# A four-layer kernel: the last two steps of the mixture layer in an order of their own, and minus-max rows moved between query transfers

## What was changed

The loop over the mixture's steps ends after step 7 (the former step 7 keeps its place); what steps 8 and 9 did is written out for each engine in another order. The value products of batch 0 leave step 7 for step 8. The maxima in these steps become eight groups in place of twelve, and four groups more are placed later, where the last slot of a unit that ends a group may hold one up to unit 11. On the DMA queue, the store and the load of the minus-max rows of tiles 0 and 1 stand at separate places between the transfers of batch 1's keys and queries. The first loads of expert weights wait until the scores of unit 3 are made. In the last regular step, tile 7's statistics and residual stand ahead of the low half of tile 6's weighted rows.

```diff
-        for s in range(STEPS_B):
+        for s in range(TT):
             small_tiles += [("TB", s - 1)] if 0 <= s - 1 < TT else []
...
+        small_tiles += [("TB", TT - 1), ("r", TT - 1), ("TC", TT - 2), ("H", TT - 1), ("TC", TT - 1)]
...
-        proj_at[7, 0] = [proj[0][5]]
+        proj_at[TT, 0] = [proj[0][5]]
...
-        places = [((TT, i), 2) for i in range(1, 5)] + [((TT + 1, 0), 2), ((TT + 1, 1), 2)]
+        places = [((TT, i), 1) for i in (1, 2, 3)] + [((TT + 1, 0), 2), ((TT + 1, 1), 3)]
...
-        places += [(("u", u, i), 1 if i < 4 else 0 if ends(u) else 1) for u in range(NU) for i in range(UP)]
+        places += [(("u", u, i), 0 if i == 4 and ends(u) and u >= 12 else 1) for u in range(NU) for i in range(UP)]
...
+                        if b and n in (0, 3):
+                            minus_max_out(n // 3)
+                        if b and n in (1, 4):
+                            minus_max_in(n // 4)
                         if n:
                             qk_load(mine[n - 1])
-                        if n == 2 and b:
-                            minus_max_rows(1)
                     qk_load(mine[-1])
-                    if b == 0:
-                        minus_max_rows(0)
...
             rings_p[1].wait_full(pool, ("v", 1))
+            ring_sc.wait_full(pool, (3, 1))
...
+                if s == TT - 1:
+                    deviation("A", "y", TT - 1, EPS * WSCALE ** 2)
                 if has_a:
+                    hw_high(a)
...
+            deviation("B", "x", TT - 1, EPS)
+            deviation("B", "y", TT - 2, EPS * WSCALE ** 2)
+            for key in proj_at[TT, 0]:
+                take_projection(key)
+            t_high("B", TT - 1, ring_s, ("TB", TT - 1))
+            deviation("C", "x", TT - 2, EPS)
+            router(TT - 1)
+            t_high("C", TT - 2, ring_s, ("TC", TT - 2))
+            hw_high(TT - 1)
+            deviation("B", "y", TT - 1, EPS * WSCALE ** 2)
+            deviation("C", "x", TT - 1, EPS)
+            t_high("C", TT - 1, ring_s, ("TC", TT - 1))
...
+                if s == TT - 1:
+                    ring_d.wait_full(dve, s)
+                    moments("A", "y", s, ring_d.at(s))
+                    residual("A", s, ring_d.at(s), ring_d.free(s))
                 if has_a:
+                    hw_low(a)
...
+            t = TT - 1
+            ring_d.wait_read(dve, t)
+            moments("B", "x", t, X[:, t, :])
+            ring_b.wait_full(dve, t - 1)
+            moments("B", "y", t - 1, ring_b.at(t - 1))
+            ln_in("B", t, XN_B, ring_s, lambda i: ("TB", i))
+            residual("B", t - 1, ring_b.at(t - 1), ring_b.free(t - 1))
+            row_maxima((TT, 1))
+            t_low("B", t, ring_s, ("TB", t))
+            ring_b.wait_read(dve, t - 1)
+            moments("C", "x", t - 1, X[:, t - 1, :])
+            offset("A", t)
+            ln_in("C", t - 1, XN_C, ring_s, lambda i: ("TC", i))
+            sparsemax(t)
+            t_low("C", t - 1, ring_s, ("TC", t - 1))
+            hw_low(t)
+            row_maxima((TT, 2))
+            offset("B", t - 1)
+            row_maxima((TT, 3))
+            ring_b.wait_full(dve, t)
+            moments("B", "y", t, ring_b.at(t))
+            residual("B", t, ring_b.at(t), ring_b.free(t))
+            ring_b.wait_read(dve, t)
+            moments("C", "x", t, X[:, t, :])
+            ln_in("C", t, XN_C, ring_s, lambda i: ("TC", i))
+            offset("B", t)
+            row_maxima((TT + 1, 0))
+            t_low("C", t, ring_s, ("TC", t))
+            row_maxima((TT + 1, 1))
...
+            hidden(TT - 2)
+            project_all(proj_at[TT, 0])
+            transposed("B", TT - 1, XN_B)
+            maxima((TT, 1))
+            router(TT - 1)
+            base(TT - 1, range(0, 1))
+            transposed("C", TT - 2, XN_C)
+            base(TT - 1, range(1, 3))
+            hw_transpose(TT - 1)
+            base(TT - 1, range(3, KC))
+            maxima((TT, 2))
+            hidden(TT - 1)
+            maxima((TT, 3))
+            maxima((TT + 1, 0))
+            transposed("C", TT - 1, XN_C)
+            maxima((TT + 1, 1))
+            for place in [(TT, 1), (TT, 2), (TT, 3), (TT + 1, 0), (TT + 1, 1)]:
+                max_transposes(place)
```

More of the change, by code:

```diff
@@ L544, in minus_max_rows, with minus_max_out @@
             def minus_max_rows(tt):
+                minus_max_out(tt)
+                minus_max_in(tt)
+            def minus_max_out(tt):
                 tile = slice(P * tt, P * tt + P)
@@ L547, in minus_max_rows, with minus_max_in @@
                 sp.dma_start(m_dram[:, tile], MROW[0:HEADS]).then_inc(S("m_out"), 16)
+            def minus_max_in(tt):
+                tile = slice(P * tt, P * tt + P)
                 sp.wait_ge(S("m_out"), 16 * (tt + 1))
@@ L827, in minus_max_all, with router, hw_high @@
                     minus_max(tt)
-            for s in range(STEPS_B):
+            def router(a):
+                ring_s.wait_full(act, ("r", a))
+                if a >= 2:
+                    act.wait_ge(S("hw"), a - 1)
+                nc.scalar.activation(RSB[:, a % 2, :], ring_s.at(("r", a))[:, 0:RN], ACT.Copy,
+                                     scale=1 / WSCALE).then_inc(ring_s.free(("r", a)), 1)
+            def hw_high(a):
+                ring_s.wait_full(act, ("H", a))
+                if a >= 2:
+                    ring_b.wait_full(act, a - 2)
+                high(HWT[:, a % 2, 0:P], ring_s.at(("H", a))[:, 0:P], 1.0, S("hw_high"))
+            for s in range(TT):
                 a, c = s - 1, s - 2
@@ L851, in _ @@
                 if has_a:
[L852 to L856, removed]
+                    router(a)
                 for i in (2, 3):
@@ L868, in _ @@
                 minus_max_all((s, 4))
+            deviation("B", "x", TT - 1, EPS)
[11 more added lines that the diff above has]
+            for place in [(TT, 1), (TT, 2), (TT, 3), (TT + 1, 0), (TT + 1, 1)]:
+                minus_max_all(place)
             for i, key in enumerate(proj[1]):
@@ L1224, in _, with hw_low @@
             V.memset(V1[:, :, HD + 1:32], 0.0).then_inc(S("v1_ones"), 1)
-            for s in range(STEPS_B):
+            def hw_low(a):
+                dve.wait_ge(S("hw_high"), a + 1)
+                low(HWT[:, a % 2, P:2 * P], ring_s.at(("H", a))[:, 0:P], 1.0, HWT[:, a % 2, 0:P], ring_s.free(("H", a)))
+            for s in range(TT):
                 a, c = s - 1, s - 2
@@ L1264, in _ @@
                     row_maxima((s, i))
+                if s == TT - 1:
+                    ring_d.wait_full(dve, s)
+                    moments("A", "y", s, ring_d.at(s))
+                    residual("A", s, ring_d.at(s), ring_d.free(s))
                 if has_a:
-                    dve.wait_ge(S("hw_high"), a + 1)
-                    low(HWT[:, a % 2, P:2 * P], ring_s.at(("H", a))[:, 0:P], 1.0, HWT[:, a % 2, 0:P], ring_s.free(("H", a)))
+                    hw_low(a)
                 split_projections(proj_at.get((s, 4), []))
                 row_maxima((s, 4))
+            t = TT - 1
[27 more added lines that the diff above has]
+            row_maxima((TT + 1, 1))
             for i, key in enumerate(proj[1]):
@@ L1653, in _, with hidden, router, base @@
             ring_lora.wait_all_free(pe)
-            for s in range(STEPS_B):
+            def hidden(c):
+                ring_s.wait_read(pe, ("H", c))
+                hi, lo = HWT[:, c % 2, 0:P], HWT[:, c % 2, P:2 * P]
+                mm(ring_b.at(c), hi, LBW[0], start=False, stop=False)
+                mm(ring_b.at(c), hi, LBW[1], start=False, stop=False)
+                mm(ring_b.at(c), lo, LBW[0], start=False, stop=True).then_inc(ring_b.full(c), 1)
+            def router(a):
+                if a == 0:
+                    pe.wait_ge(S("piece"), NW)
+                ring_s.wait_read(pe, ("TB", a))
+                ring_s.wait_free(pe, ("r", a))
+                tile = slice(P * a, P * a + P)
+                product(ring_s.at(("r", a))[:, 0:RN], [halves(XT, k, tile) for k in range(KC)],
+                        [halves(RW, k, slice(0, RN)) for k in range(KC)]).then_inc(ring_s.full(("r", a)), 1)
+            def base(a, ks):
+                tile = slice(P * a, P * a + P)
+                if ks[0] == 0:
+                    ring_b.wait_free(pe, a)
+                for k in ks:
+                    for x, w in ((0, 0), (0, 1), (1, 0)):
+                        mm(ring_b.at(a), XT[x][:, k, tile], BW[w][:, k, :], start=(k + x + w == 0), stop=False)
+                if ks[-1] == KC - 1:
+                    mm(ring_b.at(a), ONES, BB, start=False, stop=False)
+            def hw_transpose(a):
+                pe.wait_ge(S("hw"), a + 1)
+                ring_s.wait_free(pe, ("H", a))
+                nc.tensor.transpose(ring_s.at(("H", a))[:, 0:P], HWF[:, a % 2, :], IDF).then_inc(ring_s.full(("H", a)), 1)
+            def transposed(w, t, xn):
+                pe.wait_ge(S(w + "xn"), t + 1)
```

(14 more changed lines are left out.)

## The program it belongs to

```python
x = x + ln(L0_attn(ln(x)))   # quantized projections, gated MLP and its down product      ("A")
x = x + ln(L0_ffn(ln(x)))    # the mixture layer                                          ("B")
x = x + ln(L1_attn(ln(x)))   # 32 heads, one shared key and value head, causal, softmax   ("C")
x = x + ln(L1_ffn(ln(x)))    # top 2 of 8 experts                                         ("D")

def L0_ffn(x):                                   # mixture
    base_out = x @ W_base.T + b_base
    weights = sparsemax(x @ W_router.T + b_router)
    h = einsum('bsd,edr->bser', x, lora_A)
    return base_out + einsum('bser,bse,ero->bso', h, weights, lora_B)

def L1_attn(x):
    q, k, v = split(x @ Wqkv)
    scores = einsum('bhqd,bkd->bhqk', q, k) * scale + alibi      # causal
    return (softmax(scores) @ v) @ Wo
```

## Baseline

| | us |
|---|---|
| median of 3 runs | 782.27 |
| the profiled execution: its own time | 783.9 |
| its span in the trace | 782.1 |
| TensorE matmuls busy | 723.2 (92%) |
| VectorE busy | 599.1 (77%) |
| ScalarE busy | 429.2 (55%) |
| mean granted TensorE clock | 0.979 |

### Profiler output for the unedited kernel

One profiled execution on the slowest core, in us unless ns is written; L12 is line 12 of the kernel. 1 busy time (PEld: TensorE's weight loads), 2 busy tenths in 40 slices (PEclk: granted clock), 3 DMA queues, 4 the chain that ended last, 5 costly groups with the idle time before them and its releaser, 6 DMA issues.

```text
span 782.1 us, 10579 instructions
## 1 busy us (share of the span) xinstructions
PE 723.2 (92%) x4046; PEld 347.0 (44%) x4046; DVE 599.1 (77%) x1073; ACT 429.2 (55%) x589; POOL 14.2 (2%) x34
## 2 busy tenths in 40 slices
PE   0578999999999999999779999999999999999996
PEld 0333444444444455554455445444234444444442
DVE  7989989999987656654678897989458668766866
ACT  6989999999996411211111455656954233322422
POOL 1120000000000000000000000000000000000000
PEclk9989999999999999999978999999999999999998
DMA  9772222321451402005304821210410000000000
GB/s 320 214 205 84 102 68 67 95 82 54 107 177 56 148 1 30 1 3 124 42 1 77 200 28 69 96 56 0 150 67 1 1 14 14 15 0 14 15 14 27
DMA packets 23241, 55.59 MB, mean 71 GB/s; under 512 B 4456, under 2 KB 11944, under 8 KB 21048
## 3 DMA queue, kind: packets, MB, share of 16 engines
q1 hardware_dynamic: 21304, 43.51, 19.9%
q0 software_dynamic: 1888, 11.42, 4.6%
HBM read 49.38 MB, written 5.54 MB: 70 GB/s over the span
## 4 chain that ended last, share of the span: by engine, by line
PE 82%; ACT 8%; DVE 8%; issue 1%; DMA 1%; DVEq 0%; ACTq 0%
PE psum L1442 46%; PE psum L1667 9%; ACT arena L701 5%; PE psum L1625 4%; PE psum L1749 4%; PE psum L1589 4%; PE psum L1734 4%; PE psum L1709 3%; PE psum L1433 2%; ACT arena L898 2%; DVE arena L1216 2%; PE psum L1626 2%; PE psum L1736 2%; ACT arena L687 1%; PE psum L1471 1%
## 5 line engine op out<-in xcount | busy, mean ns | idle before, releaser
L1442 PE MATMUL psum<-arena 128*128 128x512 f16 (+3 forms) x1984 | 383.7, 352 | 1.6 <-DVE arena L994 1.6
L1442 PEld LDWEIGHTS psum<-arena 128*128 128x128 f16 x1984 | 178.3, 98 | 201.2 <-DVE arena L1029 2.0
L701 ACT ACTIVATE arena<-arena 128x1024 f32<-128x1024 f32 x174 | 171.6, 1058 | 5.5 <-DVE arena L1012 5.3
L1216 DVE TENSOR_REDUCE arena<-psum 128x1 f32<-128x512 f32 (+3 forms) x176 | 104.5, 636 | 18.6 <-PE psum L1626 17.2
L898 ACT ACTIVATE arena<-psum 128x1024 f32<-128x1024 f32 x80 | 79.9, 1027 | 50.7 <-PE psum L1736 26.6
L687 ACT ACTIVATE arena<-psum 128x512 f16<-128x512 f32 (+1 forms) x74 | 39.8, 566 | 119.0 <-PE psum L1433 54.4
L994 DVE SCALAR_TENSOR_TENSOR arena<-psum,arena 128x512 f16<-128x512 f32 (+1 forms) x74 | 46.1, 643 | 69.9 <-ACT arena L687 69.9
L939 ACT ACTIVATE arena<-arena 128x512 f32<-128x512 f32 x64 | 45.4, 720 | 60.1 <-DVE arena L1363 60.0
L687 ACT ACTIVATE arena<-arena 128x1024 f16<-128x1024 f32 (+3 forms) x80 | 69.5, 900 | 9.1 <-DVE arena L1151 4.8
L1667 PE MATMUL psum<-arena 128*128 128x512 f16 (+1 forms) x370 | 74.0, 351 | 0.0
L1625 PE MATMUL psum<-arena 80*128 80x128 f16 (+3 forms) x256 | 69.4, 310 | 1.8 <-DVE arena L1291 0.9
(11 more groups left out here) (105 smaller groups left out, 665.6 us busy)
## 6 DMA issues: line engine op xcount, KB each, us to landing
arena<-in_w_e POOLq DMA_DIRECT2D x8, 1024.0 KB, 5.3
arena<-in_codes_gu SPq DMA_DIRECT2D x14, 512.0 KB, 5.0
arena<-in_codes_attn SPq DMA_DIRECT2D x8, 512.0 KB, 9.9
arena<-in_x SPq DMA_DIRECT2D x4, 1024.0 KB, 7.6
arena<-q_half SPq DMA_DIRECT2D x32, 128.0 KB, 4.5
arena<-in_codes_down SPq DMA_DIRECT2D x7, 512.0 KB, 4.9
arena<-in_scales_down SPq DMA_DIRECT2D x14, 256.0 KB
q_half<-arena SPq DMA_DIRECT2D x16, 128.0 KB, 1.8
```

The source lines that it names most:

```text
L701: nc.scalar.activation(WB[n % 8], WB[n % 8], ACT.Prelu, bias=bias, scale=scale, alpha=slope).then_inc(S("line"), 1)
L1216: V.tensor_reduce(MX[:, tt, h:h + g], ring.at(key)[:, 0:g * w].rearrange("p (g w) -> p g w", g=g), AX_X, ALU.max).then_inc(ring.free(key), 1)
L1442: ins = mm(dst, l, r, start=(i == 0), stop=(i == len(pairs) - 1))
```

## Forecast, written ahead of the run

TensorE was taken as the engine of nearly the whole chain from 409 us on. Start 6.2 us earlier, less 1.4 to 2.4 us for four moved groups, net 4.3 us faster: 778.0 us, between 774.2 and 781.5.

## On the chip

New time over old: 0.9949, so faster.

The changed kernel takes 779.4 us (median of 6 runs, 776.6 to 780.12) where the kernel before takes 782.66 us in the same sessions: ratio 0.9949, 95% interval 0.9929 to 0.9969. (The ratio and its interval are taken over all runs; the two medians alone would give 0.9958.) It is faster by some half a per cent. The profiled execution took 779.07 us, its span is 777.3 us, 4.8 us under that of before. The profiled execution of the kernel before, 783.9 us, lies 1.2 us above that kernel's median, so the traces show about 1.6 us more of a gain than the medians, which lie 3.3 us apart.

What follows compares the result with a forecast made beforehand.

Steps and rivals of the forecast that it cites:

- Projection starts 6.2 us earlier, and that reaches the end almost whole: Before the second half's projections: start moves from 408.94 to near 402.7 us, 6.2 us earlier, reaching the end almost whole.
- the net of 4.3 us: Whole kernel: 6.2 us of earlier start less 1.4 to 2.4 us for four moved groups, 4.3 us faster.
- The walk through VectorE's new list: Steps eight and nine: VectorE's new order walked with old durations, tile 7's transposes near 385 us, projection near 402.7.
- The change lets tile 7 overtake: Steps eight and nine: tile 7's residual and statistics run beside tile 6's base product; projection starts 6.2 us earlier.
- The four groups as a pure payment of 1.4 to 2.4 us: Row-maximum groups moved from steps eight and nine to nearly full later stretches: 0.35 to 0.6 us each, 1.4 to 2.4 in all.
- The value products in the idle stretch, about 1.2 us: Value products (1.35 us in step seven) fill the first idle stretch; tile 7's down product ends about 1.2 us earlier.
- The low clock again ahead of the last transposes: TensorE still idles some 4 us ahead of the last transposes, so the low clock is expected again (0.7 and 0.8 granted before).
- The rival way, seven microseconds of work doubled: Low clock from 384 us until well into projection doubles some 7 us of work: about 783.5 us; no separate chance given.
- The split of the store and the load is off the path: DMA queue: splitting the minus-max store and load frees the queue, but off the path; no size given.

Runs made afterwards that it cites:

- the kernel with three changed lines: Kernel before with the eight-group placement (two lines) and batch 0's value products in step eight (one line), old order and old queue: 778.43 us, ratio 0.9944.

## Review

### Why the prediction was right in its time and wrong in its reason

The main cause of the measured gain is the placement of the row maxima: four groups, and the turning (the transpose) of tile 0's maxima with them, leave steps eight and nine. Put alone into the kernel before, with the old order of the layer norms, the placement took it from 783.34 us in that session to 780.23 us (ratio 0.9959, 0.9945 to 0.9974) and its span from 782.1 to 778.7 us, 3.4 of the whole change's 4.8 us. With one line more, the value products in step eight, the old order took 778.43 us (0.9944, 0.9932 to 0.9957), where the whole change has 0.9949 (0.9929 to 0.9969); the value products alone gave 0.9991 (0.9980 to 1.0001). Taken out of the whole change, the two parts weigh nearly alike: with twelve groups put back it has 0.9971 (0.9961 to 0.9980), with the products back in step seven 0.9968 (0.9956 to 0.9979). What singles out the placement is what each does alone, in the old order.

- **Projection starts 6.2 us earlier, and that reaches the end almost whole.** Measured 5.46 us, of which 4.82 are left behind the units. The mechanism of the sum, a stretch in which TensorE waits for VectorE ahead of one in which TensorE is nearly full, was right. That the net of 4.3 us came close is in part luck: the start was 0.7 us shorter than forecast and the payment 0.6 to 1.6 us smaller, two errors that offset each other. Between the medians the gain was 3.3 us.
- **The walk through VectorE's new list.** First transposes near 385 us, router near 387.7, last transposes near 399.4, projection near 402.7; measured 384.89, 387.40, 399.53 and 403.48. Walking the list with old durations was good to 0.8 us.
- **"The change lets tile 7 overtake" as the source of the 6.2 us: this step failed.** The list that was walked held eight groups for twelve, so the walk counted order, value products and placement together, and the argument gave it all to the order and the products. The whole change with twelve groups put back started projection only at 407.26 us, 1.68 us earlier than before, and took 0.9971 of the time before; the placement alone started it at 405.81, 3.13 us earlier.
- **The four groups as a pure payment of 1.4 to 2.4 us: mis-sized, and one-sided.** In the attention units they cost 0.78 us: from the units' first exponential to the first deviation behind them every profiled kernel with the new placement takes 144.79 us and every one with the old placement 144.00 or 144.01 us, in either order. Where they were taken away they had cost far more: 4.18 us up to the first exponential, with the placement changed alone. A group there is eight small matmuls and a reduction of 0.69 us that stand in line between a tile's transposes and the product that needs them. With one group fewer ahead of it the router started 0.91 us earlier in the old order (391.41 for 392.32); with one more in the new order it started 1.37 us later (388.77 for 387.40), a part of which is the lower clock, which had set in sooner there (small matmuls 0.31 us for 0.22). And with the old placement the turning of tile 0's maxima ended step nine: in the kernel before TensorE waited 0.82 us for VectorE, then came 0.37 us of transpose and 0.21 us of issue ahead of projection. Some 1.05 of the 4.18 us came within the projection, where the clock was back in the second batch (1.05 us) and not after three (1.44, 1.48 and 1.45 us).
- **The value products in the idle stretch, about 1.2 us.** With the placement they gave 0.8 us of span (778.7 to 777.9); in the whole change, taking them back made the last transposes start 2.65 us later, of which 0.6 us was there before step eight, 1.2 us is the products and 0.8 us came while the first transposes and what follows ran at the lower clock (1.12 us for four, not 0.66). That the products hold the clock up is not shown: with them in place and twelve groups it fell during the first transposes too (0.77 us). Alone in the kernel before, the profile moved 1.5 us and the median 0.5 us, ratio 0.9991 (0.9980 to 1.0001), which is not clear of no difference.
- **The new order of the layer norms by itself.** Its share is not resolved. Against the old order with the same placement and products, it brings the last transposes 3.04 us earlier, but the last place then holds three groups, whose matmuls ran at the lower clock (0.31 us each for 0.22) and whose third waited for VectorE: from last transposes to projection 3.95 us instead of 2.33 (3.50 in the changed kernel with the DMA queue's old order, where the clock fell a little later). At the first exponential 0.60 us are left, and the times overlap. With twelve groups it may be worth up to 0.2% (0.9971 for order and products together, 0.9991 for products alone).
- **The low clock again ahead of the last transposes: right.** They took 1.11 us for four, and the first two projection batches 1.49 us for three matmuls, the third 0.81. The granted clock over 381.2 to 403.5 us was 0.79, as over 382.3 to 409 before. The rival way, seven microseconds of work doubled, did not come: the small matmuls from 393 to 396 us took 0.22 us, the value at the full clock. (The 783.5 us named for it is 5.5 us above the forecast, less than the seven it speaks of.)
- **The split of the store and the load is off the path: right.** With it undone the kernel took 778.1 us (0.9928, 0.9911 to 0.9944), if anything less than the whole change, and the last query loads, 2.8 us later, did not lengthen the units (144.79 us in both).

Not tried: the later start of the expert-weight loads alone (the kernel with three changed lines does without it and gains as much), the new order without placement and products, and the new order with its last place thinned out.

### What to carry to other kernels

Where two engines serve each other in a short chain, small filler work that stands between a producer and its consumer is not free even if both engines show idle time there: a group of eight small matmuls and one reduction held up the product behind it by 0.9 us here. Price such a filler at both ends, where it leaves and where it lands, before crediting a new order: here moving four fillers gave 4.2 us in the profile, about 1 us of it through a clock that rose sooner, and cost 0.8. If a change has several parts, walk the list once for each part alone; a walk that hits every milestone still cannot tell which part moved them.

### What was not expected of the hardware

Executions of one and the same kernel differ by their granted clock. Of the six runs of the whole change, two took 776.6 and 776.71 us at a mean clock of 0.987, four 779.07 to 780.12 us at 0.980 to 0.982; the kernel before ranged from 782.16 us at 0.985 to 784.75 at 0.979. The spread, about 3 us, is as large as the parts that were being told apart, so medians of a few runs could not settle them alone; the marks in the timelines helped, though they too belong to single executions and move with the clock. In the profiles the switch to the lower clock falls at different places in like stretches: the four last transposes took 1.11 us in the whole change and 0.66 us in the same kernel with the rows in one place, behind the same wait of 3.36 us. The Trainium skill, "TensorE: Matmul & The Clock Gate", section "What's actually happening", says that the clock depends on how busy the engine has been of late, and that what judges this runs on by itself and does not start with the kernel. The two rows, 1.11 and 0.66 us behind the same wait, are in keeping with this and do not prove it. Which stretch made the runs of 776.6 us faster no trace here shows.
